# A decoder layer on one core: order of additions and projections on TensorE, last-step sums on VectorE, gates and final norm moved between engines

## The edit

Window steps: TensorE's additions of x for step t-1 stand between the sums and the projection of step t, instead of behind the projection; step 30 has them between the two halves of its sums. In step 31 VectorE adds the 17 weighted values, and TensorE only turns the result. At the end of the stage ScalarE's order changes, and the norm of rows 18 to 23 goes from ScalarE to VectorE. Routing: VectorE makes the gates before it sorts, TensorE turns them before its 64 sorting products, and the table of lots' experts is made behind the slots. Last norm: GpSimd's tile of each group goes to ScalarE, in the last group the tiles are shared by ScalarE and VectorE, and SyncE instead of ScalarE issues the stores.

```diff
 PARTS = ((0, 8), (8, 16), (16, 24), (24, 30), (30, 32))
 LAG = 14
+LAST_SUMS = 5
...
# TensorE
+            def sum_window(t, u, half):
+                a, n = ((0, W0), (W0, K - W0))[half]
+                if half == 0 and past(t, 2):
+                    pe.wait_ge(mixed_copied, t - 1)
+                pe.wait_ge(av_ready, 2 * t + half + 1)
+                for w in range(n):
+                    for c in range(C):
+                        last = nc.tensor.matmul(psum[:, u, c * P:(c + 1) * P], av_prod[half][:, w, c * P:(c + 1) * P],
+                                                ident, start=(a + w == 0 and c == 0),
+                                                stop=(a + w == K - 1 and c == C - 1), skip_group_check=True)
+                last.then_inc(av_used, 1)
+            def turn_last_sum():
+                pe.wait_ge(mixed_copied, CHUNK - 2)
+                pe.wait_ge(last_av_ready, 2 + LAST_SUMS)
+                for c in range(C):
+                    last = nc.tensor.matmul(psum[:, 1, c * P:(c + 1) * P], av_last[0][:, 0, c * P:(c + 1) * P], ident,
+                                            start=(c == 0), stop=(c == C - 1), skip_group_check=True)
+                last.then_inc(av_used, 2)
+            def project_out(t, u):
                 pe.wait_ge(mixed_copied, t + 1)
...
                 last.then_inc(y_done, 1)
+            def mix(t, u, i):
+                for half in range(2):
+                    sum_window(t, u, half)
                 if past(t, 1):
                     add_x(t - 1, 1 - u, i if u else i - 1)
+                project_out(t, u)
...
             steps(pe, CHUNK - 2, mix, 4)
-            mix(CHUNK - 2, 0, CHUNK // 2 - 1)
-            mix(CHUNK - 1, 1, CHUNK // 2 - 1, av_last, last_av_ready)
+            sum_window(CHUNK - 2, 0, 0)
+            add_x(CHUNK - 3, 1, CHUNK // 2 - 2)
+            sum_window(CHUNK - 2, 0, 1)
+            turn_last_sum()
+            project_out(CHUNK - 2, 0)
+            project_out(CHUNK - 1, 1)
+            add_x(CHUNK - 2, 0, CHUNK // 2 - 1)
             add_x(CHUNK - 1, 1, CHUNK // 2 - 1)
...
+            pe.wait_ge(gates_made, 4)
+            nc.tensor.transpose(psum[0:TOP * TILES, 3, 0:P], top_v.rearrange("p k t -> p (k t)"), ident).then_inc(routing_products, 1)
             for j in range(TOP * TILES):
...
             last.then_inc(routing_products, 1)
-            pe.wait_ge(gates_made, 4)
-            nc.tensor.transpose(psum[0:TOP * TILES, 3, 0:P], top_v.rearrange("p k t -> p (k t)"), ident).then_inc(routing_products, 1)
             keep_running(12, ident)
             pe.wait_ge(routed, 2)
+            pe.wait_ge(past_made, 9)
             pe.wait_ge(w_low_made, 4 * N_EXP)
# ScalarE (mixed_out is split into copy_mixed and parts_of_y)
-            for t in range(CHUNK - LAG, PARTS[2][1]):
-                norm1(t)
             take_mean(CHUNK - 4)
-            mixed_out(CHUNK - 2, 0)
-            keep(CHUNK - 3, 1)
             take_spread(CHUNK - 4)
+            keep(CHUNK - 3, 1)
             take_mean(CHUNK - 3)
             take_spread(CHUNK - 3)
-            mixed_out(CHUNK - 1, 1)
...
+            copy_mixed(CHUNK - 2, 0)
+            copy_mixed(CHUNK - 1, 1)
+            parts_of_y(CHUNK - 2, 0)
+            parts_of_y(CHUNK - 1, 1)
+            for t in range(CHUNK - 2, CHUNK):
+                keep(t, t % 2)
+                take_mean(t)
+                take_spread(t)
...
-                for t in range(QT - 1):
+                for t in range(QT if g < GROUPS3 - 1 else QT // 2):
                     nc.scalar.activation(sum3[:, g, t, :], sum3[:, g, t, :], ACT.Identity, bias=bias3[:, g, t:t + 1],
                                          scale=rstd3[:, g, t:t + 1]).then_inc(out_ready, 1)
-                act.wait_ge(out_ready, (QT - 1) * (g + 1))
-                act.wait_ge(last_ready, g + 1)
-                act.dma_start(out_group[g].rearrange("(p t) e -> p t e", p=P), sum3[:, g]).then_inc(out_stored, 16)
# GpSimd, last norm
                 root(rstd3[:, g, :], QT, B + g + 1)
-                pool.wait_ge(rstd_ready, B + g + 1)
-                t = QT - 1
-                nc.gpsimd.tensor_scalar(sum3[:, g, t, :], sum3[:, g, t, :], mean3[:, g, t:t + 1], rstd3[:, g, t:t + 1],
-                                        ALU.subtract, ALU.mult).then_inc(last_ready, 1)
# VectorE
+            def add_rows(into, rows, signal, count):
+                done(nc.vector.tensor_tensor(into, into, rows, ALU.add), signal, count)
+            first, second = av_last
+            dve.wait_ge(last_av_ready, 2)
+            add_rows(first[:, 0:8, :], second[:, 0:8, :], last_av_ready, 3)
+            add_rows(first[:, 0:4, :], first[:, 4:8, :], last_av_ready, 4)
+            add_rows(first[:, 0:2, :], first[:, 2:4, :], last_av_ready, 5)
+            add_rows(first[:, 0, :], first[:, 1, :], last_av_ready, 6)
+            add_rows(first[:, 0, :], first[:, 8, :], last_av_ready, 7)
...
-                for t in range(a, z):
+                for t in range(max(a, CHUNK - LAG), z):
...
+            norm_rows(2)
             norm_rows(3)
...
             low_part(N_EXP - 1, 0, 1)
+            dve.wait_ge(count_and_gap, 2)
+            (the four operations on top_v that make the gates, until now behind the table of lots' experts)
...
-            (the table of lots' experts, slot_past to slot_word, and the gates)
-            dve.wait_ge(routing_products, 2)
+            dve.wait_ge(routing_products, 3)
...
             nc.vector.scalar_tensor_tensor(slot_dst, ...).then_inc(routed, 1)
+            (the table of lots' experts, slot_past to slot_word)
             low_part(N_EXP - 1, 1, 0)
             low_part(N_EXP - 1, 1, 1)
...
             shift3(GROUPS3 - 1)
+            g = GROUPS3 - 1
+            for t in range(QT // 2, QT):
+                nc.vector.tensor_scalar(sum3[:, g, t, :], sum3[:, g, t, :], mean3[:, g, t:t + 1], rstd3[:, g, t:t + 1],
+                                        ALU.subtract, ALU.mult).then_inc(last_ready, 1)
# SyncE
+            for g in range(GROUPS3):
+                if g < GROUPS3 - 1:
+                    sp.wait_ge(out_ready, QT * (g + 1))
+                else:
+                    sp.wait_ge(out_ready, QT * g + QT // 2)
+                    sp.wait_ge(last_ready, QT // 2)
+                sp.dma_start(out_group[g].rearrange("(p t) e -> p t e", p=P), sum3[:, g]).then_inc(out_stored, 16)
             sp.wait_ge(out_stored, 16 * GROUPS3)
```

More of the change, by code:

```diff
@@ L221, in decoder_layer @@
         spot_i = next_low("route", 2, TOP, TILES).bitcast(I32)
-        slot_pair = carve(mid, rest_at, SLOTS).bitcast(I32)
+        gates_t = carve(mid, rest_at, P)
+        slot_pair = carve(mid, rest_at + 2 * TOP * TILES + 10, SLOTS).bitcast(I32)
         slot_past = next_low("route", SLOTS, N_EXP)
         slot_f = next_low("route", 4, SLOTS)
-        gates_t = carve(low, LOW - EW // 2 - P, P)
         is_slot = next_low("route", TOP * TILES, SLOTS).bitcast(BF16)
@@ L248, in decoder_layer @@
         w_exp = carve(mid, scale_at + 8, 2).bitcast(I32)
-        assert scale_at + 10 <= QK + K * E
+        assert scale_at + 10 + SLOTS <= QK + K * E
         gate_col = next_low("experts", 4, 1)
@@ L530, in _ @@
             for a, z in PARTS:
[L531 to L534, removed]
+                sp.wait_ge(x1_ready, min(z, CHUNK - LAG))
+                if z > CHUNK - LAG:
+                    sp.wait_ge(x1_last, z - (CHUNK - LAG))
                 sp.dma_start(x1_chunk[:, a:z, :], q_all[:, a:z, :]).then_inc(x1_stored, 16)
@@ L605, in _ @@
             pe.wait_ge(fills_made, 2)
-            def mix(t, u, i, products=av_prod, ready=av_ready):
-                if past(t, 2):
+            def sum_window(t, u, half):
+                a, n = ((0, W0), (W0, K - W0))[half]
+                if half == 0 and past(t, 2):
                     pe.wait_ge(mixed_copied, t - 1)
[L611 to L618, removed]
+                pe.wait_ge(av_ready, 2 * t + half + 1)
[13 more added lines that the diff above has]
+            def project_out(t, u):
                 pe.wait_ge(mixed_copied, t + 1)
@@ L872, in _, with copy_mixed @@
                     win_sigmoids(0)
-            def mixed_out(t, u):
+            def copy_mixed(t, u):
                 act.wait_ge(av_used, 2 * t + 2)
@@ L879, in mixed_out, with parts_of_y @@
                                      ACT.Copy).then_inc(mixed_copied, 1)
+            def parts_of_y(t, u):
                 act.wait_ge(y_done, t + 1)
@@ L887, in mixed_out @@
                 nc.scalar.activation(tanh_y[:, u, :], tanh_y[:, u, :], ACT.Copy, scale=0.5, bias=0.5).then_inc(y_parts, 1)
+            def mixed_out(t, u):
+                copy_mixed(t, u)
+                parts_of_y(t, u)
             def copy_queries(t, u):
@@ L979, in _ @@
                 window(t, t % 2, t // 2, GROUP - CHUNK, more=False)
-            for t in range(CHUNK - LAG, PARTS[2][1]):
-                norm1(t)
             take_mean(CHUNK - 4)
```

(30 more changed lines are left out.)

## The computation

```python
def attn(x):                       # window attention, K = 17 positions, 16 heads of 16
    q = ln(silu(x @ Wq)); k = ln(silu(x @ Wkv[:, :C])); v = silu(x @ Wkv[:, C:])
    width, sharp = ...             # from silu(x @ Wwin + bwin)
    scores = stack([sum(q * k_pad[:, w:w + L]) for w in range(K)]) * SCALE
    soft_mask = sigmoid((width - rel) * sharp)
    attn = softmax(scores - (1 - soft_mask) * 1e4)
    out = sum(attn[..., w] * v_pad[:, w:w + L] for w in range(K))
    return silu(out @ Wout)
def xattn(query, key, value):      # causal, one head of 256, key = value = ctx
    return softmax((query @ key.T - tri * 1e10) / 16) @ value
def ffn(x):                        # 8 experts, 2 for each token, FFN = 1024
    top_v, top_i = top_k(x @ router_w.T, 2)
    w = softmax(top_v)
    return sum over e of w_e * (gelu(x @ w1[e].T) @ w2[e].T)
x = layernorm(x + attn(x))
x = layernorm(x + xattn(x, ctx))
x = layernorm(x + ffn(x))
```

## The kernel as it stood

| what | value |
|---|---|
| time, median of 3 runs | 1147.09 us (1147.08 to 1148.13) |
| profiled execution: its time / its span | 1148.99 us / 1147.1 us |
| mean granted TensorE clock | 0.947 of full |
| TensorE (PE) busy | 961.8 us (84%) |
| VectorE (DVE) busy | 805.4 us (70%) |
| GpSimd (POOL) busy | 720.6 us (63%) |
| ScalarE (ACT) busy | 477.5 us (42%) |
| chain that ended last, by engine | PE 48%, POOL 18%, issue 18%, DVE 11%, ACT 3%, DMA 2% |

### Profiler output for the unedited kernel

One profiled execution on the slowest core, in us unless ns is written; L12 is line 12 of the kernel. 1 busy time (PEld: TensorE's weight loads), 2 busy tenths in 40 slices (PEclk: granted clock), 3 DMA queues, 4 the chain that ended last, 5 costly groups with the idle time before them and its releaser, 6 DMA issues.

```text
span 1147.1 us, 25137 instructions
## 1 busy us (share of the span) xinstructions
PE 961.8 (84%) x8195; PEld 777.5 (68%) x8196; DVE 805.4 (70%) x1162; ACT 477.5 (42%) x1127; POOL 720.6 (63%) x469
## 2 busy tenths in 40 slices
PE   9983079998998999878888479999999999999950
PEld 5542079897898888866666367777777777777740
DVE  5899999999999998238888864444444444444435
ACT  3676234445555554435656322323333233332314
POOL 4575499999999999400001155666666666666536
PEclk9998589999999999989999779999999999999985
DMA  3362102221121122477685412222222222222226
GB/s 105 76 119 42 39 23 66 69 69 51 64 69 62 53 68 69 165 266 228 216 275 181 165 39 38 43 46 44 43 46 41 46 44 43 46 42 46 33 44 273
DMA packets 69916, 100.24 MB, mean 87 GB/s; under 512 B 9248, under 2 KB 51680, under 8 KB 68928
## 3 DMA queue, kind: packets, MB, share of 16 engines
q1 hardware_dynamic: 52816, 76.85, 21.4%
q0 software_dynamic: 15904, 18.66, 10.5%
q10 hardware_dynamic: 1152, 4.19, 0.9%
HBM read 73.82 MB, written 26.25 MB: 87 GB/s over the span
## 4 chain that ended last, share of the span: by engine, by line
PE 48%; POOL 18%; issue 18%; DVE 11%; ACT 3%; DMA 2%; POOLq 0%; SPq 0%; DVEq 0%; ACTq 0%
PE psum L769 17%; PE psum L777 11%; POOL mid L1202 9%; PE psum L779 5%; PE psum L615 3%; PE psum L595 2%; POOL arena L1207 2%; PE psum L761 2%; PE psum L658 2%; DVE arena L1585 1%; POOL arena L1193 1%; POOL arena L1213 1%; PE psum L581 1%; POOL arena L1226 1%; PE psum L707 1%
## 5 line engine op out<-in xcount | busy, mean ns | idle before, releaser
L615 PE MATMUL psum<-consts,mid 128*128 128x128 f32 x2176 | 252.6, 277 | 53.0 <-POOL mid L1202 52.9
L769 PE MATMUL psum<-arena 128*128 128x128 f16 x3408 | 286.8, 219 | 5.2 <-issue 3.4
L769 PEld LDWEIGHTS psum<-arena 128*128 x3408 | 238.4, 98 | 76.9 <-issue 10.0
L615 PEld LDWEIGHTS psum<-consts,mid 128*128 128x128 f32 x2176 | 247.7, 193 | 62.6 <-issue 49.3
L1202 POOL TENSOR_TENSOR mid<-arena 128x2304 f32<-128x2304 f32 (+1 forms) x62 | 251.2, 4073 | 9.3 <-POOL arena L1193 7.6
L777 PE MATMUL psum<-arena 128*128 x568 | 215.2, 380 | 4.9 <-DVE arena L1734 1.2
L1281 POOL DMA_INDIRECT sum_dram<-arena,mid x71 | 141.4, 1992 | 42.1 <-issue 19.8
L1743 DVE SCALAR_TENSOR_TENSOR arena<-psum,arena 128x256 f32<-128x256 f32 x71 | 34.3, 483 | 186.2 <-ACT arena L1101 118.3
L1435 DVE TENSOR_REDUCE arena<-mid 128x272 f32<-128x4624 f32 x32 | 158.8, 4964 | 1.4 <-ACT mid L903 1.0
L1101 ACT ACTIVATE arena<-psum,arena 128x256 f32<-128x256 f32 x71 | 33.6, 473 | 296.1 <-PE psum L779 296.1
L779 PE MATMUL psum<-arena 128*128 x568 | 154.8, 273 | 0.0
(11 more groups left out here) (195 smaller groups left out, 1473.9 us busy)
## 6 DMA issues: line engine op xcount, KB each, us to landing
arena<-w_t SPq DMA_DIRECT2D x64, 256.0 KB, 2.9
arena<-w_t SPq DMA_DIRECT2D x16, 1024.0 KB, 10.6
arena<-x SPq DMA_DIRECT2D x32, 128.0 KB, 2.1
arena<-x_dram SPq DMA_DIRECT2D x8, 512.0 KB, 5.4
arena<-ctx_t SPq DMA_DIRECT2D x8, 512.0 KB, 6.3
arena<-ctx SPq DMA_DIRECT2D x8, 512.0 KB, 7.0
x_dram<-mid SPq DMA_DIRECT2D x8, 512.0 KB, 3.3
arena<-sum_dram SPq DMA_DIRECT2D x8, 512.0 KB, 7.3
```

The costliest lines, as they stand in the source:

```text
L615: last = nc.tensor.matmul(psum[:, u, c * P:(c + 1) * P], products[half][:, w, c * P:(c + 1) * P], ident, start=(a + w == 0 and c == 0), st ...
L769: last = nc.tensor.matmul(dst, block_of(w, e, 0, c * F + j * P, P), x[:, u, c * P:(c + 1) * P], start=(k == 0 and c == 0), stop=(k == 2 an ...
```

## Timing with the edit

The edit hardly moved the run time (-0.47%).

The changed kernel takes 1142.3 us (median of 14 executions, 1138.61 to 1145.09) against 1147.65 us: ratio 0.9953, 95% interval 0.9943 to 0.9963. That is 5.35 us faster where 9.1 were forecast, and just above the range. The profiled execution took 1141.35 us with a span of 1139.4 us, so it is one of the quicker ones; that of before (1148.99 us) is one of the slower ones, and the two spans differ by 7.7 us.

| landmark, us from the start | before | after | stretch up to it |
|---|---|---|---|
| VectorE's product of step 31 starts | 461.26 | 463.30 | +2.0 |
| TensorE's first product of the attention | 501.02 | 496.78 | -6.3 |
| VectorE's first operation of the routing | 645.81 | 642.13 | +0.6 |
| TensorE's first product of the experts | 679.78 | 676.33 | +0.2 |
| VectorE's first statistics of the last norm | 1119.00 | 1114.72 | -0.8 |

What follows compares the result with a forecast made beforehand. The prediction took VectorE to set the pace in the window steps, with TensorE working alone on the last step's sums. Savings of 7.5 + 0.8 + 0.8 = 9.1 us gave 1138.0 us, range 1134.5 to 1141.5.

Steps and rivals of the forecast that it cites:

- Steady steps: no gain from x ahead of the projection: Window steps: adding x in TensorE's gap ends its work sooner, but nothing waits for TensorE; no gain over 32 steps.
- The feared delay of VectorE by a later projection (15 us): Window steps, strongest way to end slower: late projection makes ScalarE hold VectorE 0.5 us in each of 30 steps: 1153 us.
- End of the window stage: 7.5 us: Step 31: VectorE adds the products in about 4.2 us instead of TensorE's 7.60 us sums; chain moves forward, 7.5 us saved.
- Routing: 0.8 us: Routing: filler starts about 3 us sooner, VectorE's last weight parts move hardly at all; 0.8 us saved.
- Last norm: 0.8 us: Last norm: GpSimd's 1.24 us per group goes, VectorE's statistics run at nearly the same pace; 0.8 us saved.

## Looking back

### Why the prediction was wrong, and what it had right

The main cause of the outcome: the change gained at the end of the window stage and in the last norm (6.3 and 3.4 us between the two traces), and gave part back because VectorE's new additions and a product on GpSimd hold each other up there, and TensorE waits 2.28 us for that product. With this wait in place about half of the executions are late: they lie above 1142.5 us, up to 1145.2. With VectorE's additions held until the product was done, the kernel took 1139.63 us instead of 1142.3 (1144.0 in a second series); with the additions left as they were and the wait filled by nine unused matmuls, 1139.65. That the late executions are those with TensorE at half clock behind the wait is the likeliest reason, but it is inferred, not seen.

**Steady steps: no gain from x ahead of the projection.** Right. A step takes 10.29 us before and after, since VectorE is busy all through it. The feared delay of VectorE by a later projection (15 us) didn't come. What was missed: TensorE's idle time of a step now lies in one piece ahead of the sums, 0.73 us, and 2.3 us instead of 1.5 where GpSimd computes norm factors. Behind these waits of 2.3 us TensorE ran at half clock in 9 of 18 cases over the six traces that have them, and in none of 9 cases with waits of 1.5 to 1.7 us. Mostly the slack of the step took it up. In the profiled execution, where the sums took 10.68 us instead of 7.86, most of the 2 us by which step 31 started later came from there. But it doesn't carry the median: with the old order in the steady steps, none of them was at half clock in the trace, and the time stayed at 1142.61 us.

**End of the window stage: 7.5 us.** This is the step that failed. The forecast let VectorE add the last step's products in 4.2 us, and moved TensorE's addition of x for step 29 between the halves of step 30's sums without any wait for it. The chain was read rightly: with the additions held back, the stretch from the last product to the attention was 32.2 us instead of 39.8, which is 7.5. That the figure is met so closely is in part luck: up to the filler matmuls ahead of the attention it is 6.9 us, and the filler itself took 6.80 us there and 8.04 before (6.8 to 8.1 over all nine traces). But the additions were priced alone, by the rate of a product that reads one operand from PSUM; even held back, the five took 5.20 us. Added up from two SBUF operands beside GpSimd, the first of them took 4.61 us instead of 2.29, since GpSimd was still weighting values, until 470.56 us; then GpSimd's small product took 2.78 us instead of 0.73, since VectorE held on. The Trainium skill has the rule (SBUF — State Buffer, section "SBUF: two separate sides"): VectorE, with two SBUF inputs, and a GpSimd instruction that reads SBUF share a port pair, and who starts first keeps it for the whole instruction. The trace agrees: 468.08 + 4.61 = 472.69 us is 2.1 us after GpSimd's end, about the addition's own 2.29. VectorE's product of step 31, with one operand in PSUM, ran beside the same GpSimd work at 4.75 us in every trace.

So the forecast missed that TensorE's addition of x for step 29 depends on that product. Between the traces the wait costs about 1.3 us (33.5 against 32.2). The rest is the late executions. Of 26 executions that keep the wait (the changed kernel, and the one with the old order in the steps), 13 lie above 1142.5 us, up to 1145.2. Of ten with the wait shortened or filled, none does: 1138.4 to 1141.4. Filling it left the stretch to the attention at 33.6 us in the trace, so what went are the late executions. With the wait lengthened to 4.91 us the trace shows a granted clock of 0.50 behind it, and the attention 6.3 us later for 2.6 us more of waiting.

What stays open: no trace of one of the late executions was kept. In all five traces with the wait of 2.28 us, of executions between 1138.9 and 1141.4 us, the sums behind it took 3.73 us, at full clock. The half clock there is thus inferred from what filling and lengthening the wait did. The mean granted clock of an execution doesn't decide it: it is 0.943 over the 13 late ones and 0.946 over the 13 others, but also 0.944 with the additions held, where none was late. And with three unused matmuls behind each step's projection the wait of 2.28 us stayed, and yet none of five executions was late (1139.1 to 1141.5 us); why isn't shown.

**Routing: 0.8 us.** It gave nothing: 33.97 us from VectorE's first operation to the experts before, 34.20 after. The forecast let TensorE's filler start 3 us sooner, and took VectorE's last weight parts, for which the experts also wait, to move hardly at all. TensorE's filler did end early, and then TensorE waited 5.65 us for these weight parts, as the forecast half saw. They moved the wrong way: from VectorE's first operation to their end it is 31.1 us instead of 30.7. VectorE makes the gates now where it had waited 0.86 us for TensorE's products ahead of its scan. But the table of lots' experts, made later, no longer covers TensorE's last sorting products, and VectorE waits 1.31 us for those.

**Last norm: 0.8 us.** It gave 3.4. The forecast took VectorE's statistics to run "at nearly the same pace" as GpSimd, so that GpSimd's tile of each group would go for nothing. That was the error: VectorE went at 2.33 us a group before only because it waited for GpSimd in each group (0.3 us in the timeline). Freed of that, it went at 2.04 us, seven times 0.29 us. The remaining 1.3 us lie behind the last group's norm factors (8.5 us to the end before, 7.2 after), where two engines now share the tiles and SyncE issues the store; these two weren't separated.

The sum of quick executions, near 1139 us, thus meets the forecast of 1138.0 by two errors that cancel: 2.6 us too little for the norm, and too much for routing and the contended additions. That is luck. The median has the late executions on top.

### What to carry to other kernels

When work moves to VectorE, look at what GpSimd does at that time: a row of the same operation with one operand in PSUM is no price for one with both in SBUF. When idle time of TensorE is gathered into one piece, even off the critical path, look at the granted clock behind it, and time many executions: a quick trace may hide what half of the executions pay. An engine that keeps step with a slower one shows the other's pace, not its own. When work moves within an engine's program, ask which wait it covered at its old place.

### What the runs showed of the hardware

- TensorE fell from 2.4 to 1.2 GHz behind waits of 2.3 us ahead of a step's sums (in 9 of 18 cases) and behind one of 4.9 us, not behind 1.5 to 1.7 us (0 of 9), and not behind the wait of 2.28 us at the end of the window stage in the five traces that have it. The wait was 2.32 to 2.35 us where the clock fell and 2.33 to 2.36 us where it didn't. The sums of a step then took 9.20 to 10.81 us instead of 7.86.
- A fp32 addition of 128x2048 on VectorE took 2.29 us alone and 4.61 us when it started beside a GpSimd product on SBUF; the GpSimd product behind it took 2.78 instead of 0.73 us.
- Nine unused matmuls of 128x128 in fp32 (2.17 us) in the wait of 2.28 us made the kernel faster, not slower: 1139.65 us against 1142.3.
